# First attention: the values as three products of high and low parts

### What is the reference?

```python
def _L0_xattn_ref(queries, keys, values, Wq, bq, Wk, bk, Wv, bv, Wo, bo):
    B, M, N = (2, 512, 512)
    D_MODEL = 256
    H, DH = (16, 64)
    ...
    Q = split_heads(queries @ Wq.T + bq)
    K = split_heads(keys @ Wk.T + bk)
    V = split_heads(values @ Wv.T + bv)
    e = jnp.einsum('bhmd,bhnd->bhmn', Q, K)
    a = jax.nn.softmax(e, axis=-1)
    O = jnp.einsum('bhmn,bhnd->bhmd', a, V)
    O = O.transpose(0, 2, 1, 3).reshape(O.shape[0], O.shape[2], H * DH)
    return O @ Wo.T + bo
...
    x = x + _L0_xattn_ref(_layernorm(x, axis=-1), ctx_1024, ctx_1024, L0_xattn_Wq, ...)
```

### What was edited?

The V weights are loaded and split with those of Q and K (384 columns in place of 256 in each of the two parts). A V product of 128 columns by fp32 becomes three fp32r products of 128 columns each, of the parts of context (stationary) and weights (moving). The load of the unsplit V weights goes away, and GpSimd's split of the next group's weights now waits until the second V fill has been taken.

```diff
-            loads = 3 if att.bias else 1
+            loads = (2 if att.parted else 3) if att.bias else 1
...
-                v_cols = slice(2 * cols, 3 * cols)
-                qk_cols = slice(0, cols if att.given else 2 * cols)
+                part_cols = slice(0, cols if att.given else 3 * cols)
...
-                    if att.parted:
-                        sp.dma_start(wqkv[:, :, v_cols], a[nm + "_wqkv"][g][:, :, v_cols]).then_inc(w_loaded, 16)
-                    else:
+                    if not att.parted:
                         sp.dma_start(wqkv[:], a[nm + "_wqkv"][g]).then_inc(w_loaded, 16)
...
-                    sp.dma_start(wqkv[:, :, qk_cols], a[nm + "_wqkv"][g][:, :, qk_cols]).then_inc(wqk_loaded, 16)
+                    sp.dma_start(wqkv[:, :, part_cols], a[nm + "_wqkv"][g][:, :, part_cols]).then_inc(wqk_loaded, 16)
...
-                    ws = [sb(nm + "_w" + part, [P, KT, cols if att.given else 2 * cols], F32R, own)
+                    ws = [sb(nm + "_w" + part, [P, KT, cols if att.given else 3 * cols], F32R, own)
                           for part in ("_high", "_low")]
...
                         elif kind == "V":
                             for i in range(kpb):
                                 t = f[1] * kpb + i
-                                for kt in range(KT):
+                                for kt in range(KT) if att.parted else ():
+                                    for n, (u, v) in enumerate([(0, 0), (0, 1), (1, 0)]):
+                                        last = nc.tensor.matmul(FB[:, i * cols:(i + 1) * cols],
+                                                                cs[u][:, kt, b * SK + t * P:b * SK + (t + 1) * P],
+                                                                ws[v][:, kt, 2 * cols:3 * cols],
+                                                                start=(kt == 0 and n == 0),
+                                                                stop=(kt == KT - 1 and n == 2))
+                                for kt in range(0 if att.parted else KT):
                                     last = nc.tensor.matmul(FB[:, i * cols:(i + 1) * cols],
...
-                        nc.gpsimd.tensor_copy(ws[0][:], wqkv[:, :, qk_cols]).then_inc(w_high, 1)
+                        nc.gpsimd.tensor_copy(ws[0][:], wqkv[:, :, part_cols]).then_inc(w_high, 1)
                         pool.wait_ge(w_high, g + 1)
-                        nc.gpsimd.tensor_tensor(ws[1][:], wqkv[:, :, qk_cols], ws[0][:], ALU.subtract).then_inc(w_split, 1)
+                        nc.gpsimd.tensor_tensor(ws[1][:], wqkv[:, :, part_cols], ws[0][:], ALU.subtract).then_inc(w_split, 1)
...
-                        if att.parted and ph[0] == "first":
-                            split_w(1)
-                        elif att.parted and ph[0] == "mid" and ph[2] == 2:
-                            split_w(ph[1] + 2)
+                        if att.parted and (ph[0] == "first" or ph[0] == "mid" and ph[2] == 2):
+                            if not att.given:
+                                pool.wait_ge(fill_taken, fills_before(att, ph, att.index(ph[0], ("V", 1)) + 1))
+                            split_w(1 if ph[0] == "first" else ph[1] + 2)
```

### What does the profiler show before the change?

One profiled execution on the slowest core, in us unless ns is written; L12 is line 12 of the kernel. 1 busy time (PEld: TensorE's weight loads), 2 busy tenths in 40 slices (PEclk: granted clock), 3 DMA queues, 4 the chain that ended last, 5 costly groups with the idle time before them and its releaser, 6 DMA issues. The chain is left out here.

```text
span 2354.4 us, 40962 instructions
## 1 busy us (share of the span) xinstructions
PE 2071.0 (88%) x14282; PEld 1577.6 (67%) x14283; DVE 1244.8 (53%) x2342; ACT 975.4 (41%) x1778; POOL 321.0 (14%) x360
## 2 busy tenths in 40 slices
PE   5999999999799696689999968758999999889994
PEld 3777777776688465456566646545767766779994
DVE  5555565555222365468677763145666765641111
ACT  3554544454332223256565642244555555211110
POOL 1111111110200200001010001021211213020002
PEclk9999999999999797889999998879999999899997
DMA  2400000002722800100000006322111110242311
GB/s 71 134 11 10 10 10 10 5 8 113 253 76 74 308 7 3 48 9 2 11 2 9 3 22 199 121 88 88 51 42 45 47 47 14 94 170 78 118 63 60
DMA packets 92722, 149.16 MB, mean 63 GB/s; under 512 B 11563, under 2 KB 68787, under 8 KB 88371
## 3 DMA queue, kind: packets, MB, share of 16 engines
q1 hardware_dynamic: 64984, 116.59, 14.7%
q10 hardware_dynamic: 23808, 20.98, 2.6%
q0 software_dynamic: 3840, 10.49, 1.4%
HBM read 103.33 MB, written 44.70 MB: 63 GB/s over the span
## 5 line engine op out<-in xcount | busy, mean ns | idle before, releaser
L754 PE MATMUL psum<-ident,L_prob 128*128 128x128 f32 x3136 | 427.8, 280 | 47.0 <-ACT L_probT L969 37.0
L754 PEld LDWEIGHTS psum<-ident,L_prob 128*128 128x128 f32 x3136 | 354.4, 143 | 159.9 <-ACT L_prob L905 81.8
L1037 DVE TENSOR_REDUCE L_negmax<-psum 128x1 f32<-128x1024 f32 x256 | 301.6, 1220 | 256.8 <-PE psum L711 256.8
L905 ACT ACTIVATE L_prob<-psum,L_negmax 128x1024 f32<-128x1024 f32 x256 | 283.5, 1111 | 286.5 <-DVE L_negmax L1037 286.5
L726 PE MATMUL psum<-L_probT,L_V 128*64 128x256 f32 (+2 forms) x3200 | 349.6, 389 | 9.3 <-ACT L_probT L969 9.3
L711 PE MATMUL psum<-L_K,L_Q 64*128 64x512 f32 (+1 forms) x2048 | 294.8, 416 | 15.2 <-ACT L_prob L905 7.8
L1185 DVE COPY L_probT<-psum 128x512 f32<-128x512 f32 x392 | 252.7, 685 | 79.4 <-PE psum L754 73.2
L726 PEld LDWEIGHTS psum<-L_probT,L_V 128*64 128x64 f32 (+2 forms) x3200 | 188.8, 131 | 140.8 <-issue 71.4
L969 ACT COPY L_probT<-psum 128x512 f32<-128x512 f32 x392 | 210.6, 584 | 137.1 <-PE psum L754 135.1
L711 PEld LDWEIGHTS psum<-L_K,L_Q 64*128 64x128 f32 (+1 forms) x2048 | 181.4, 188 | 78.2 <-issue 35.2
L905 ACT ACTIVATE L_prob<-L_prob,L_negmax 128x1024 f32<-128x1024 f32 x128 | 147.6, 1153 | 156.8 <-DVE L_negmax L1057 156.8
(11 more groups left out here) (352 smaller groups left out, 2723.3 us busy)
## 6 DMA issues: line engine op xcount, KB each, us to landing
L3f_up_sb<-in_L3f_up SPq DMA_DIRECT2D x8, 1888.0 KB
k_ahead<-ahead_stage ACTq DMA_DIRECT2D x32, 256.0 KB, 3.7
L0f_up_sb<-in_L0f_up SPq DMA_DIRECT2D x8, 1024.0 KB
v_ahead<-values_stage ACTq DMA_DIRECT2D x32, 256.0 KB, 3.5
L_k_raw<-k_ahead SPq DMA_DIRECT2D x16, 512.0 KB, 3.5
L_V<-v_ahead SPq DMA_DIRECT2D x16, 512.0 KB, 3.3
L_mraw<-in_L_mask SPq DMA_DIRECT2D x2, 2048.0 KB, 19.1
ctxT<-in_L3f_down SPq DMA_DIRECT2D x4, 944.0 KB
```

The source lines that it names most:

```text
L754: last = nc.tensor.transpose(TR[i][:, j * P:(j + 1) * P], prob[:, s % att.probs, kt * P:(kt + 1) * P], ident[:])
L905: nc.scalar.activation(prob[:, s % att.probs, :], src, ACT.Exp, bias=negmax[:, s:s + 1], accum_out=sums[:, s:s + 1]).then_inc(prob_ready, 1)
L1037: nc.vector.tensor_reduce(negmax[:, s:s + 1], SPAN[s % 2], AX_X, ALU.max, negate=True).then_inc(max_ready, 1)
```

### How fast was the old version?

| What | Before |
| --- | --- |
| Median of three runs | 2358.49 us |
| The profiled execution, its own time | 2356.16 us |
| Its span in the trace | 2354.4 us, 40962 instructions |
| PE (TensorE matmul) busy | 2071.0 us, 88% |
| PEld (weight load, overlaps PE) busy | 1577.6 us, 67% |
| DVE (VectorE) busy | 1244.8 us, 53% |
| ACT (ScalarE) busy | 975.4 us, 41% |
| POOL (GpSimd) busy | 321.0 us, 14% |
| V products in fp32 (line 667), all attentions that have them | 768 instructions, 97.2 us |

### Did it help?

New time over old: 1.0125, so slower.

The change makes the kernel slower: 2390.06 us, the median of four runs (2382.51 to 2394.84), beside 2358.51 us before. The ratio is 1.0125 with a 95% interval of 1.0091 to 1.0158.

The account below looks back on a forecast made before the run. The prediction took TensorE as the bound where the change acts: 32 value fills add 27 to 34 us and the start perhaps 2 us, giving 2391 us, with a range of 2377 to 2470 us reaching toward a worse case.

Parts of the forecast that it names:

- TensorE bounds the stretch, and what a fill costs goes onto the end: Between 100 and 530 us TensorE is busy 428.94 of 430 us, so added value-fill time lengthens the kernel one for one.
- The price of one rounded product of 128 columns: In each value fill, 24 new rounded instructions cost 110 to 119 ns each, since loading a stationary block takes about that.
- What a fill costs more: Each value fill takes 2.6 to 2.9 us, 0.85 to 1.1 more than before; 32 fills add 27 to 34 us.
- The worse case: In value fills, rounded products under 256 columns cost two instructions of 112 ns each: 5.4 us a fill, near 2474 us.
- The way to the other side: In value fills, block loads hide behind 128 columns: 1.44 us a fill, near 2347 us; chance of over 0.5% faster 0.05.
- GpSimd's larger and later split: Between second value fill and next query products, splitting both parts takes 2.9 us, hidden within 8.15 us.
- The start: At the kernel's start, the first split and two fills run with little beside them, adding perhaps 2 us.

### Why was the prediction right, and where it missed?

**The main cause of the outcome.** TensorE loads a 128x128 stationary block for every product, and for products of 128 columns that load, 111 to 112 ns, is what paces them. A value fill (eight products of the V projection; each phase of the first attention has two fills) had 16 such instructions in fp32, two for each product, and has 24 now, three for each. So the two fills of a phase grew from 1.89 and 1.79 us to 2.73 and 2.71 us. The 30 fills that lie beside other work added 26.0 us, 0.87 us each. The stage behind the first attention starts 29.9 us later: the other 3.9 us are 0.5 at the kernel's start and two stretches of the trace of after, at 62 and 594 us, in which TensorE's granted clock was 0.50 where the same work had 1.00 before. Whether the change brings these about is open. The kernel ends 31.5 us later (2390.06 against 2358.51 us). With half the stationary block and all 128 columns the products came 60 ns apart and that stage started 43.8 us earlier than with the whole block; with half the columns and the whole block they stayed 111 ns apart and it moved by 0.4 us. So it is the block and not the columns, and not a fixed price of an instruction.

**TensorE bounds the stretch, and what a fill costs goes onto the end.** Right. Between 100 and 530 us TensorE was busy 428.94 of 430 us before and 428.98 after. A phase took 32.62 us before and 34.35 after, 1.73 us more, and its two fills had grown by 1.76 us. With the fp32 products put back and all the rest of the change left in, the kernel took 2359.00 us; with two of the three products, that is 16 instructions again, 2359.56 us.

**The price of one rounded product of 128 columns.** Forecast at 110 to 119 ns, from the gate products of a later stage, which stream 8 columns and are 110 ns apart, and from rounded products of 256 columns 120 ns apart; measured 112 ns. The forecast called each block a new one. In fact the first two of three products share theirs, and it is loaded again all the same: with the third product left out, the other two still start 0.11 us apart. The Trainium skill's page "TensorE: Matmul & The Clock Gate", section "LDWEIGHTS (loading the stationary operand)", puts a load at the number of its columns divided by 1.2, in ns, which gives estimates of 107 for 128 columns and 53 for 64. At the full granted clock the trace is near it: 112 ns with 128, and 60 ns with 64, where the streaming may set the pace. The same page's section "Back-to-back issue gap" gives about 81 ns for a stream of loads and products of 128 columns; here such a stream runs at 112 ns, and the measurement decides.

**What a fill costs more, put at 0.85 to 1.1 us, and 27 to 34 us for 32 fills.** Sized a little too high. It took the 1.79 us of a phase's second fill for all of them, while the first took 1.89 us in most phases. The growth was 0.92 and 0.84 us, 0.87 on average over 30 fills, or 26.0 us; the two fills at the start added nothing in these traces. That the forecast of 2391 us lies within 1 us of the 2390.06 measured is in part luck: this term was too high by some us, the 2 us put on the start measured 0.5, and the two stretches at the lower clock made up for most of that.

**The worse case, where each rounded product would cost as much as an fp32 one (5.4 us for a fill, 2474 us in all).** It did not come. Each product is one instruction in the trace, and 24 of them take 2.73 us. The range reached to 2470 us for its sake, far above the 2390.06 us measured.

**The way to the other side, loads that hide wholly behind 128 columns (2347 us).** It did not come either: a fill of 1.44 us would have needed 60 ns for each product, and these came 60 ns apart only with half the stationary block.

**GpSimd's larger and later split stays hidden.** Right: 2.65 us for both parts where 2.9 were estimated, and it ended 2.65 us ahead of the query products that wait for it. The room was smaller than forecast: the 8.15 us were counted from the fill's start, and from the split's start to the query products were 5.38 us after. With the fp32 products put back behind the same split the kernel took 2359.00 us, so the split adds nothing that can be measured.

**The start, put at 2 us more.** This term missed what was measured by 1.5 us: the first scores start 0.52 us later. TensorE's timelines, first before, then after:

```profile
22.94 0.77 PE L619 MATMUL psum<-L_x_high,L_w_high 128*128 128x512 f32 x1 [6.16 <-DVE L_x_low L1192]
...
34.10 3.78 PE L667 MATMUL psum<-L_wqkv,ctxT 128*128 128x128 f32 x16 [0.78 <-ACT L_k_raw L876]
38.67 2.05 PE L667 MATMUL psum<-L_wqkv,ctxT 128*128 128x128 f32 x16 [0.78 <-DVE L_V L1098]
41.50 1.66 PE L711 MATMUL psum<-L_K,L_Q 64*128 64x512 f32 x12 [0.78 <-DVE L_V L1098]
```

```profile
23.51 0.76 PE L616 MATMUL psum<-L_x_high,L_w_high 128*128 128x512 f32 x1 [6.92 <-DVE L_x_low L1196]
...
34.66 0.33 PE L665 MATMUL psum<-L_w_high,ctx_high 128*128 128x128 f32 x1 [0.78 <-ACT L_k_raw L880]
...
38.34 0.33 PE L665 MATMUL psum<-L_w_high,ctx_high 128*128 128x128 f32 x1 [0.78 <-DVE L_V L1102]
...
42.02 1.67 PE L715 MATMUL psum<-L_K,L_Q 64*128 64x512 f32 x12 [0.79 <-DVE L_V L1102]
```

The first products start 0.57 us later. The two fills then take no longer together than before, because the first of them ran at half speed in the trace of before (16 instructions in 3.78 us) and at full speed in the one of after (38.34 less 34.66 is 3.68 us with the wait behind it, and the second fill needs the same). The clock explains it: the slow fill's instructions start 0.21 us apart, as products do where 0.50 is granted, and the clock records of these two traces begin with an entry of 1.00 at 37.8 us before and at 34.6 us after, just where the products turn fast. In the run with the fp32 products put back both of these fills ran at full speed and took 2.84 us each with the wait behind. So at one speed the start would have cost some 2.3 us, an estimate: 0.57 and twice 0.84. The small cost measured was the luck of these two executions.

### What carries over to other kernels?

Here a product with a stationary block of 128 columns costs its load, 112 ns, if it streams 128 columns or fewer, so count loads, not passes or columns. At 128 columns three rounded products (336 ns) replace one fp32 product of two instructions (224 ns) at a loss. At 256 columns it could be a gain: in the output projection the four instructions of two fp32 products take 0.97 us (187.50 to 188.47 us after), and six rounded ones at 120 ns would take 0.72 us. That is an estimate; no run tried it. Before parting a product, read the distance of starts of a product that streams next to nothing; in this kernel the gate products, 8 columns at 110 ns, had the answer in them. Consecutive products with one stationary block did not share its load by themselves; where two moving parts can lie side by side, rounded products of 256 columns started 120 ns apart and those of 128 columns 112.

### What did the runs show of the hardware that was not expected?

With a stationary block of 64 columns the same 128 streamed columns took 60 ns in place of 112: the count of the block's columns sets the price, though its rows and the streamed columns stay the same. Whether the 60 ns are the load or the streaming can't be told from these runs.

The load's price goes with the clock. At the lower level (0.50 granted, 1.2 GHz) products with a whole 128x128 block start 0.21 us apart in place of 0.11, with 64 streamed columns as with 128. These rows are from the kernel with half the columns, and then from the one with two of the three products:

```profile
34.00:48.00 14.00, 10.26 (x46) 8.90 (x45) 5.78 (x6) 2.67 (x3) 0.04 (x1) 0.50 0.00 1
38.09 0.40 PE L665 MATMUL psum<-L_w_high,ctx_high 128*128 128x64 f32 x1
38.31 0.40 PE L665 MATMUL psum<-L_w_low,ctx_high 128*128 128x64 f32 x1
```

```profile
38.00:44.00 6.00, 5.21 (x23) 3.96 (x23) 2.96 (x3) 0.15 (x1) 0.00 (x0) 0.50 0.00 0
38.43 0.41 PE L665 MATMUL psum<-L_w_high,ctx_high 128*128 128x128 f32 x1
38.64 0.41 PE L665 MATMUL psum<-L_w_low,ctx_high 128*128 128x128 f32 x1
```

At the kernel's start TensorE ran at half its speed in the trace of after while the view shows a granted clock of 1.00. This is its busy time by engine from 20 to 26 us after, and rounded products of 512 columns in that stretch and later:

```profile
20.00:26.00 6.00, 2.49 (x6) 1.82 (x6) 5.68 (x4) 2.26 (x3) 1.19 (x1) 1.00 0.21 67
```

```profile
24.07 0.63 PE L616 MATMUL psum<-L_x_low,L_w_high 128*128 128x512 f32 x1
24.50 0.63 PE L616 MATMUL psum<-L_x_high,L_w_low 128*128 128x512 f32 x1
...
224.17 0.40 PE L616 MATMUL psum<-L_x_low,L_w_high 128*128 128x512 f32 x1
224.41 0.39 PE L616 MATMUL psum<-L_x_high,L_w_low 128*128 128x512 f32 x1
```

They are 0.43 us apart in the first stretch, after 6.92 us in which TensorE waited, and 0.24 us apart later, with 1.00 shown both times: by 512 columns these distances are 1.2 and 2.1 columns in a ns. It is the lower level all the same. The clock record of this trace has no entry ahead of 34.6 us, and the view shows 1.00 where there is none. In the traces with half the columns, with half the block and with the fp32 products put back, the record begins earlier, and the same products, 0.43 us apart as well, stand at 0.50 to 0.53. So the speed at a place is read from the distance of starts as well as from the granted clock.
